# Layer norm statistics of the last five x tiles moved from VectorE to ScalarE in a graph network kernel

## What was changed

VectorE computes `bn_stats` and `bn_aggr` for tiles 0 to 19. For tiles 20 to 24 ScalarE computes the row sums with a Copy pass that accumulates, scales them to the mean and the negative mean, and runs a Square pass with the negative mean as bias that accumulates the squared deviations; each pass waits for the one before. Both are written into `bnmv`, where VectorE reads mean and variance after it has waited for ScalarE. `seg_f` takes the passes' outputs, which nobody reads.

```diff
+    STAT_FROM = NX - 5
...
+        stats = carve(3 * (NX - STAT_FROM))
         minus = carve(P // 2, f16)
+        n_stat = NX - STAT_FROM
+        row_sum, row_sq, neg_mean = (stats[:, n_stat * i:n_stat * (i + 1)] for i in range(3))
...
             v.wait_ge(x_loaded, 32)
-            for k in range(NX):
+            for k in range(STAT_FROM):
                 nc.vector.bn_stats(bnst[:, k, :], xs[:, k, :]).then_inc(dv, 1)
-            chain[0] += NX
+            chain[0] += STAT_FROM
             v.wait_ge(dv, chain[0])
             edge_keys(0)
-            for k in range(NX):
+            for k in range(STAT_FROM):
                 nc.vector.bn_aggr(bnmv[:, k, :], bnst[:, k, :]).then_inc(dv, 1)
-            chain[0] += NX
+            chain[0] += STAT_FROM
             v.wait_ge(dv, chain[0])
+            v.wait_ge(stats_ready, 2)
             nc.vector.tensor_scalar(lnve, bnmv[:, :, 1], 1e-5, None, ALU.add).then_inc(ln_var, 1)
             copy_first_skey()
...
+            act.wait_ge(x_loaded, 32)
+            for i in range(n_stat):
+                nc.scalar.activation(seg_f[:, 0, 0:H], xs[:, STAT_FROM + i, :], ACT.Copy, accum_out=row_sum[:, i:i + 1]
+                                     ).then_inc(stat_done, 1)
+                act.wait_ge(stat_done, i + 1)
+            nc.scalar.activation(neg_mean, row_sum, ACT.Copy, scale=-1.0 / H).then_inc(stat_done, 1)
+            nc.scalar.activation(bnmv[:, STAT_FROM:NX, 0], row_sum, ACT.Copy, scale=1.0 / H).then_inc(stats_ready, 1)
+            act.wait_ge(stat_done, n_stat + 1)
+            for i in range(n_stat):
+                nc.scalar.activation(seg_f[:, 0, 0:H], xs[:, STAT_FROM + i, :], ACT.Square, bias=neg_mean[:, i:i + 1],
+                                     accum_out=row_sq[:, i:i + 1]).then_inc(stat_done, 1)
+                act.wait_ge(stat_done, n_stat + i + 2)
+            nc.scalar.activation(bnmv[:, STAT_FROM:NX, 1], row_sq, ACT.Copy, scale=1.0 / H).then_inc(stats_ready, 1)
             act.wait_ge(keyT_ready, 1)
             nc.scalar.activation(
                 keys5[:, 0:BG, :, 1, :],
```

More of the change, by code:

```diff
@@ L256, in gnn_gated_recurrent_kernel @@
         ln_var = sem("ln_var")
+        stat_done = sem("stat_done")
+        stats_ready = sem("stats_ready")
         ln_sd = sem("ln_sd")
```

## What the kernel has to compute

```python
def _layernorm(x, axis=-1, eps=1e-05):
    m = jnp.mean(x, axis=axis, keepdims=True)
    v = jnp.var(x, axis=axis, keepdims=True)
    return (x - m) / jnp.sqrt(v + eps)

def step(h, _):
    messages = h[col] @ W_msg.T + b_msg
    agg = jax.ops.segment_sum(messages, row, num_segments=num_nodes)
    gi = agg @ W_ih.T + b_ih
    gh = h @ W_hh.T + b_hh
    i_r, i_z, i_n = jnp.split(gi, 3, axis=-1)
    h_r, h_z, h_n = jnp.split(gh, 3, axis=-1)
    r = jax.nn.sigmoid(i_r + h_r)
    z = jax.nn.sigmoid(i_z + h_z)
    n = jnp.tanh(i_n + r * h_n)
    return ((1.0 - z) * n + z * h, None)

h = jnp.maximum(_layernorm(x, axis=-1), 0.0)
# edge_index = stack([src, dst]); row, col = edge_index; h after five steps is added to x
```

## The kernel as it stood

| what | us |
|---|---|
| median of three runs (lowest, highest) | 645.45 (644.35, 646.24) |
| the profiled execution: its own time | 644.59 |
| the profiled execution: its span | 641.9 |
| TensorE (PE) busy | 588.2 (92%) |
| VectorE (DVE) busy | 396.8 (62%) |
| ScalarE (ACT) busy | 222.5 (35%) |

### Its profile

The page is one execution under the profiler, slowest core; times in us unless marked ns, Lnnn a source line. Parts: engine busy times, 40 slices in busy tenths (PEclk is TensorE's granted clock), DMA queues, the critical chain, the costliest instruction groups (busy, mean ns, idle before and its releaser), DMA issues.

```text
span 641.9 us, 8540 instructions
## 1 busy us (share of the span) xinstructions
PE 588.2 (92%) x3359; PEld 306.5 (48%) x3359; DVE 396.8 (62%) x717; ACT 222.5 (35%) x421; POOL 33.9 (5%) x33
## 2 busy tenths in 40 slices
PE   2277989998899999999989999999999999999994
PEld 1164555565554454444444444445444455444453
DVE  6979999999953785777784333353333344333334
ACT  0597966666646421122231111131111122111121
POOL 2485000000000000000000000000000000000000
PEclk9999999999999999999999999999999999999997
DMA  5149887977880230000022000022000024000111
GB/s 136 40 96 200 131 162 135 154 136 134 143 155 1 49 55 2 0 1 0 2 49 54 0 2 0 1 50 53 0 0 0 0 49 98 25 0 17 32 33 54
DMA packets 124231, 36.07 MB, mean 56 GB/s; under 512 B 115777, under 2 KB 122976, under 8 KB 124194
## 3 DMA queue, kind: packets, MB, share of 16 engines
q1 hardware_dynamic: 123474, 33.94, 28.0%
q0 software_dynamic: 720, 1.61, 0.9%
HBM read 5.28 MB, written 1.60 MB: 11 GB/s over the span
## 4 chain that ended last, share of the span: by engine, by line
PE 68%; DVE 22%; ACT 5%; issue 3%; DMA 1%; DVEq 0%; ACTq 0%
PE ps L1339 40%; DVE adj L659 16%; PE ps L1357 12%; PE ps L1365 2%; ACT adj L968 2%; PE ps L1301 1%; PE ps L1307 1%; PE ps L1303 1%; PE ps L1306 1%; PE ps L1304 1%; PE ps L1300 1%; DVE msgs L801 1%; PE ps L1252 1%; PE ps L1212 1%; DVE work L659 1%
## 5 line engine op out<-in xcount | busy, mean ns | idle before, releaser
L1339 PE MATMUL ps<-adj,msgs 126*128 126x504 f16 (+2 forms) x1400 | 269.0, 352 | 1.4 <-ACT work L1070 1.4
L1339 PEld LDWEIGHTS ps<-adj,msgs 126*128 126x128 f16 (+1 forms) x1400 | 126.7, 98 | 144.8 <-issue 11.5
L659 DVE TENSOR_TENSOR adj<-work,adj 128x3072 f16<-128x3072 f16 (+1 forms) x129 | 138.5, 1158 | 5.3 <-PE ps L1212 5.3
L719 DVE SCALAR_TENSOR_TENSOR work<-ps,cols,work 128x504 f32<-128x504 f32 (+1 forms) x35 | 23.9, 682 | 186.3 <-PE ps L1357 153.3
L1212 PE MATMUL ps<-adj 128*128 128x150 f16 x972 | 80.9, 222 | 20.6 <-DVE adj L659 15.3
L1212 PEld LDWEIGHTS ps<-adj 128*128 128x128 f16 x972 | 63.8, 99 | 63.2 <-DVE adj L659 26.9
L1252 PE MATMUL ps<-adj,msgs 126*128 126x504 f16 x288 | 83.9, 375 | 0.0
L987 ACT ACTIVATE msgs<-ps 128x450 f16<-128x450 f32 x132 | 71.7, 550 | 32.9 <-PE ps L1212 31.1
L1040 ACT ACTIVATE work<-ps,cols 128x504 f32<-128x504 f32 (+1 forms) x34 | 21.8, 641 | 154.8 <-PE ps L1357 141.7
L1357 PE MATMUL ps<-work,WihT 128*128 128x504 f32 (+1 forms) x132 | 59.1, 529 | 0.0
L1070 ACT ACTIVATE work<-ps 128x504 f32<-128x504 f32 (+1 forms) x28 | 15.2, 543 | 122.4 <-PE ps L1339 51.2
(11 more groups left out here) (154 smaller groups left out, 439.8 us busy)
## 6 DMA issues: line engine op xcount, KB each, us to landing
msgs<-in_x_dram SPq DMA_DIRECT2D x6, 252.0 KB
out_dram<-msgs SPq DMA_DIRECT2D x6, 252.0 KB
msgs<-msgs SPq DMA_TRANSPOSE x28, 3.1
adj<-msgs SPq DMA_TRANSPOSE x19, 5.7
adj<-in_L_gnn_W_ih_dram SPq DMA_DIRECT2D x1, 192.0 KB, 3.0
adj<-in_L_gnn_W_hh_dram SPq DMA_DIRECT2D x1, 192.0 KB, 3.2
adj<-in_dst_dram,adj POOLq DMA_INDIRECT x10, 5.8
msgs<-adj SPq DMA_TRANSPOSE x7, 3.8
```

The source lines that it names most:

```text
L659: ins = nc.vector.tensor_tensor(slot[q][:, at:at + rows * width].rearrange("p (t j d) -> p t j d", t=rows, d=2), key.broadcast_to(shape), ...
L719: nc.vector.scalar_tensor_tensor(out=t[:, 0:w], in0=psH[:, 0:w], scalar=bcol[:, 5:6], in1=r[:, 0:w], op0=ALU.add, op1=ALU.mult).then_inc(g ...
L1339: last = nc.tensor.matmul(bank[:, 0:w], msgs[0:ROWS[k], mpart(0, k, part):mpart(0, k, part) + H], adj[0:ROWS[k], k * RS + TW * j:k * RS + ...
```

## A guess before measuring

VectorE was taken to set the pace between 14 and 26 us; of at most 0.9 us gained there, ScalarE's tie left 0.5 us: 645.45 - 0.5 = 645.0 us, range 643.9 to 646.7.

## Timing with the edit

The kernel needs nearly the same time, 0.17% less.

The changed kernel takes 644.34 us (median of 18 runs, 642.96 to 645.05) against 645.54 us for the kernel before (18 runs). The ratio is 0.9983, 95% interval 0.9976 to 0.9989: 1.2 us faster, by the interval between 0.7 and 1.5 us. The profiled execution took 642.96 us with a span of 640.5 us (before 644.59 and 641.9).

What follows compares the result with a forecast made beforehand.

Steps and rivals of the forecast that it cites:

- Moved work is not all gained, because a gather becomes the limit: Before VectorE's first edge keys: 0.98 us of statistics removed, but source window lands about 18.97, so keys move 19.55 to 19.0.
- VectorE gains at most about 0.9 us: VectorE before the one-hot compares: earlier keys plus five aggregates fewer (0.35 us) gain about 0.9 us at most.
- ScalarE is a tie and eats a part of that: ScalarE before the key copy: passes 7.5 us plus copies 0.7 us end at 21.8, VectorE wants them at 21.9; 0.5 us gained.
- A table load for Square, or slow passes, could turn it into a loss of 1.5 us: ScalarE's statistics: 1.28 us table load, or x at 14.5 and 0.9 us passes, end near 24; 647 us; slower chance 0.07.
- The size: Whole kernel: 0.5 us gained, 645.45 to 645.0 us; chances 0.06 faster, 0.87 the same, 0.07 slower.
- Anything up to this size is under 0.3% of the kernel: Whole kernel: even the ends, 0.9 us won or 1.5 us lost, stay under 0.3% of the time (1.9 us).

## Afterwards

### Why the time fell by 1.2 us, and what the prediction had right and wrong

The main cause: VectorE's work in front of the first one-hot compare became shorter, and this stretch is on the path to the end. Counted from the moment when GpSimd issues the gather of the first edge window, the first big compare came 8.49 us later before the change and 7.67 us later with it, 0.82 us less. The way is VectorE's statistics, the first keys, the aggregates, then the compare. Of the 0.82 us 0.45 us come from five `bn_stats` fewer (gather to first keys 4.55 us before, 4.10 after) and 0.37 us from what follows the keys, mostly the five aggregates fewer (1.76 us for 25, 1.43 us for 20). With the 25 `bn_stats` put back and the rest of the change kept the compare came 8.35 us after that issue; this is 0.68 us more than with 20, and not 0.45, because both in this execution and in that of the changed kernel x landed some 0.2 us after VectorE asked for it, and only the longer statistics pass this on to the keys. From that compare to the last step all but one of the six profiled kernels took 608.24 to 608.36 us, so the saving arrives whole in the last step.

**Moved work is not all gained, because a gather becomes the limit: right.** The prediction said that five statistics of 0.98 us would move the first edge keys by only 0.55 us, from 19.55 to about 19.0, since the source window lands 2.7 us after its issue. With the change the keys started at 18.72, 2.83 us after the issue at 15.89, behind a wait of 0.31 us; relative to the window gather they moved by 0.45 us. With ten tiles' statistics left out altogether the keys still started 2.83 us after the issue, behind a wait of 1.51 us. The Trainium skill, in "DMA: Bandwidth & Descriptors", section "Anatomy of one DMA — SWDGE (gpsimd) path", gives a fixed cost of about 2.0 us plus the bytes at 436 GB/s; for the window of 105 by 256 words (107.5 KB) an estimate from it is 2.25 us. The traces have 2.7 us from issue to landing, which decides; no run here varied the bytes. It holds for this stretch only: the four later gathers of source windows in the trace of before took 7.6 us in the median.

**VectorE gains at most about 0.9 us: right.** It was 0.82 us, counted from the gather's issue.

**ScalarE is a tie and eats a part of that: wrong, and the step that made the predicted gain too small.** The prediction put ten accumulating passes at 0.75 us each and the three small copies at 0.7 us, 8.2 us in all, ending at 21.8. Measured were 0.43 us for each pass that sums and 0.53 us for each that squares, 5.25 us in all, ending at 19.69, which is 1.57 us before the transposed keys come. All but one of the terms were too large. The pass itself was put at 0.40 us, from the normalising passes; Square lasts 0.40 us, but Copy only 0.31. The accumulator's read was added with its whole duration of 0.21 to 0.30 us; it lasts 0.19 us and overlaps the pass (it starts at 14.65, while the pass from 14.44 still has 0.10 us to go), so it adds 0.09 us. The wait, an estimate of 0.1 us, took 0.03 to 0.04 us, from the read's end to the next pass. The three copies took 0.44 us. The other input was wrong the other way: x landed at 14.44, not at 13.6. The margin was also compared with the key copy's old start of 22.12; by the prediction's own numbers the keys, and so this copy, would come 0.55 us earlier, at about 21.6, and ScalarE's 21.8 would have been late for it. That ScalarE cost nothing is shown by the kernel in which its passes were left out: 7.64 us from gather to compare against 7.67 us, and 644.42 us against 644.34 us.

**A table load for Square, or slow passes, could turn it into a loss of 1.5 us: it did not come.** The first Square pass starts at 16.84, 0.12 us after the copy before it, with no load between. The Trainium skill, in "ScalarE: Activation LUTs", section "Table sets: the hidden batching unit", says that cheap functions such as relu and copy are part of every set and that two functions of one set share one load. The trace agrees for Copy, and shows Square to need no load beside it either; the one load that both traces have at this place, in front of Sqrt, takes 1.28 us. The other half of that danger is real, but needs more tiles: with ten on ScalarE VectorE waited 2.1 us for the result and the kernel took 646.41 us, 1.1 us more than before.

**The size: 0.5 us gained was forecast, 1.2 us was measured**, with 0.7 as the lower end of the interval. The term that was mis-sized is the 0.4 us that ScalarE was thought to take back; it took back nothing (0.03 us). The bound of 0.9 us that the prediction named for VectorE was the better forecast, as ScalarE had slack. That the median shows 1.2 rather than 0.8 stays unexplained and within the interval. In the profiled executions 0.38 us of the shift come from a first window gather that was issued earlier (14.62 against 15.00); over six executions this issue moved between 14.62 and 15.49 us, and none of the instructions that lead to it was changed by an edit, except one early memset in the two kernels that leave statistics out (15.49 and 15.44); with ten tiles on ScalarE, without that memset, it was 15.43. This part of the traces' shift is luck, as far as is known.

**Anything up to this size is under 0.3% of the kernel: right.** 1.2 us are 0.19%.

### What to carry to other kernels

Work shed by the engine that sets the pace is gained only until the next thing that the stretch waits for arrives. Look up when that lands (here a gather that takes 2.7 us in this stretch) before counting the saving, and stop moving work at that point: past five tiles only the aggregates still gave something on VectorE (0.29 us, with the statistics left out altogether), and with ten tiles on ScalarE the change turned into a loss.

When costing work for an idle engine, take the distance between starts of a like sequence, not the sum of durations of its parts. And compare executions from a common event on the path rather than from zero: here the start of that event alone moved by 0.9 us, as much as the effect.

### What the runs showed of the hardware that was not expected

An accumulating pass on ScalarE over 128 by 128 float32 costs 0.43 us from start to start as Copy and 0.53 us as Square with a bias column, each including the read of the accumulator and the wait for it. A plain Relu pass with bias and scale columns takes 0.40 us.

In the kernel with ten tiles' statistics left out, the granted TensorE clock fell for a moment. Busy time by stretch in that kernel (us; PE, PEld, DVE, ACT, POOL busy with counts, then granted clock, DMA share, GB/s):

```profile
40.00:44.00 4.00, 2.46 (x27) 1.88 (x25) 1.91 (x2) 4.00 (x12) 3.39 (x3) 0.99 1.21 202
44.00:48.00 4.00, 3.84 (x21) 2.33 (x21) 3.53 (x8) 2.37 (x7) 3.39 (x3) 0.59 0.56 122
48.00:52.00 4.00, 3.44 (x37) 2.46 (x37) 3.96 (x6) 3.48 (x8) 0.26 (x1) 1.00 1.16 224
```

Between 44 and 48 us it was 0.59, a mean over time at 2.4 and at 1.2 GHz, where the five others show 1.00. Before it fell TensorE had been busy for 2.46 of 4 us; the others, which kept the clock, had 2.21 to 2.63. Two matmuls of the feature product took 1.83 us on the chain instead of 0.93, and this kernel's way from the first compare to the last step is 0.44 to 0.56 us longer than that of the five others. So a shift of a few tenths of a microsecond can be undone in one execution by when the clock is granted; whether the ten tiles' earlier start has part in it was not tried. Four of this kernel's ten executions have a mean granted clock of 0.991, the lowest seen, and three of the 33 of the kernel before.
